# Two local-attention layers as one run of 16 tiles, each half's feed-forward inside the other half's tiles

## What was changed

The two layers become one run of 16 tiles (32 steps). The feed-forward of a half is cut into pieces that stand between the steps of the next four tiles: the shift and its statistics in step 9 of a group of eight, the norm in step 10, transposes in 11, the hidden units and the first output rows in 12, the last rows and the residual in 13. The hidden units are now of 256 tokens instead of 512. Only the feed-forward of the last half stands alone, after the tiles. Tiles 8 and 12 need the feed-forward of the group just done, so their head, and that of the two tiles behind each, can't run ahead: they are listed in RESTART with tile 0, and their heads stand together in the last steps of the tile before. There VectorE instead of GpSimd adds the two rotated products (`first_sum`). GpSimd now takes the power of the norms ahead of the sum. The probabilities of both steps of a tile are transposed into one bank. The last residual (`kept`) is added by halves. Cut to its core, in the order TensorE, GpSimd, VectorE (ScalarE's order follows the same places):

```diff
-        LOW_HEADS = (7, 8, 9, 10)
+        LATE = (("stream", 0), ("stream", 1), ("ff", 0), ("stream", 2), ("ff", 1), ("stream", 3), ("ff", 2), ("ff", 3))
+        NU = 2 * NT * DEPTH
+        RESTART = (0, 8, 12)
...
+        def headed(n, upto):
+            return n - n % HT in RESTART and n % HT <= upto
...
+                def turn_shifted(g):
+                    pe.wait_ge(s["xn_ready"], 2 * 8 + g + 1)
+                    pe.wait_ge(s["v3_ready"], HT * min(g + 2, 4))
+                    for k, t in enumerate(tiles(g % B)):
+                        last = pe.transpose(bank[6][:, k * P:(k + 1) * P], xn[:, t, :], ident)
+                    last.then_inc(s["xT_ps"], 1)
+                def hidden(g, i):
+                    h, c = divmod(i, CH3)
+                    n = 2 * CH3 * g + i
+                    if i == 0:
+                        pe.wait_ge(s["xlo_ready"], low_at("ff", g))
+                        pe.wait_ge(s["w3lo_ready"], 2 * (g // B) + 2)
+                    if i >= 2:
+                        pe.wait_ge(s["prod_ready"], n - 1)
+                    cols = slice((g % B) * S + h * 256, (g % B) * S + h * 256 + 256)
+                    for up in range(2):
+                        w_h, w_l = w3_parts(g // B, 4 * INNER + ((1 - up) * CH3 + c) * P, P)
+                        last = three(bank[3 + 3 * (i % 2)][:, up * 256:up * 256 + 256], w_h, w_l, x_hi[:, cols], x_lo[:, cols])
+                    last.then_inc(s["hid_ps"], 1)
+                def out_rows(g, h):
+                    layer = g // B
+                    if h == 0:
+                        if g == 0:
+                            pe.wait_ge(s["b2row_ready"], 1)
+                        pe.wait_ge(s["qkT_ready"], 2 * HT * min(g + 2, 4))
+                        pe.matmul(bank[5], ones3[:, :], b2row[:, layer, :].unsqueeze(1).to_broadcast([1, HT, P]),
+                                  start=True, stop=False)
+                    pe.wait_ge(s["prod_ready"], 2 * CH3 * g + CH3 * (h + 1))
+                    for k in (2 * h, 2 * h + 1):
+                        for c in range(CH3):
+                            last = pe.matmul(bank[5][:, k * P:(k + 1) * P], prod[:, c, k * P:(k + 1) * P],
+                                             wf[:, layer, INNER + c * P:INNER + (c + 1) * P],
+                                             start=False, stop=(k == HT - 1 and c == CH3 - 1))
+                    last.then_inc(s["out_ps"], 1)
+                def feed_forward(g):
+                    for i in range(4):
+                        hidden(g, i)
+                    out_rows(g, 0)
+                    hidden(g, 4)
+                    hidden(g, 5)
...
-                for u in range(2 * NT):
-                    t, odd = divmod(u, 2)
-                    if u + 1 < 2 * NT:
+                for u in range(NU):
+                    n, odd = divmod(u, 2)
+                    g, at = (u - 9) // 8, (u - 9) % 8 + 9
+                    fed = 0 <= g < 3
+                    restart = n + 1 if odd and n + 1 in RESTART else None
+                    if restart is None and u + 1 < NU:
                         sim(u + 1)
-                    if not odd and t + 2 < NT:
-                        proj(t + 2, 2)
-                    if u >= 1:
-                        pv(u - 1)
-                    if odd and t > 0:
-                        out3(t - 1)
-                    if not odd and 0 < t < NT - 1:
-                        turn_qk(t + 1, 0)
-                    turn_p(u)
                     if not odd:
-                        if t + 3 < NT:
-                            proj(t + 3, 0)
-                        if t + 1 < NT:
-                            turn_qk(t + 1, 1)
-                    elif t + 3 < NT:
-                        proj(t + 3, 1)
-                    if u == 11:
-                        shift(0)
-                    if u == 14:
-                        turn_x(8 + layer, jf, 0)
-                pv(2 * NT - 1)
-                def hid_w(e, c, up):
-                    return w3_parts(layer, 4 * INNER + ((1 - up) * CH3 + c) * P, P)
-                units = [(0, b, c) for b in range(B) for c in range(CH3)]
-                hidden3(layer, units, hid_w, 0)
-                hidden3(layer, units, hid_w, 1)
-                out3(NT - 1)
-                shift(1)
-                feed_forward3(layer, units, hid_w, 2)
-                if layer == 0:
-                    turn_stream(1, 0)
+                        turned = n + 1 < 2 * NT and n + 1 not in RESTART
+                        if n + 2 < 2 * NT and not headed(n + 2, 1):
+                            proj(n + 2, 2)
+                        if u >= 1:
+                            pv(u - 1)
+                        if turned:
+                            turn_qk(n + 1, 0)
+                        turn_p(u)
+                        if n + 3 < 2 * NT and not headed(n + 3, 2):
+                            proj(n + 3, 0)
+                        if turned:
+                            turn_qk(n + 1, 1)
+                        if n + 1 in RESTART:
+                            proj(n + 1, 0)
+                            out3(n - 1)
+                            proj(n + 1, 1)
+                        if fed and at == 12:
+                            feed_forward(g)
+                        continue
+                    pv(u - 1)
+                    if fed and at == 11:
+                        turn_shifted(g)
+                    if fed and at == 13:
+                        out_rows(g, 1)
+                    if restart is None:
+                        if n > 0:
+                            out3(n - 1)
+                        turn_p(u)
+                        if n + 3 < 2 * NT and not headed(n + 3, 2):
+                            proj(n + 3, 1)
+                    else:
+                        m = restart
+                        proj(m, 2)
+                        turn_p(u)
+                        proj(m + 1, 0)
+                        proj(m + 1, 1)
+                        turn_qk(m, 0)
+                        proj(m + 1, 2)
+                        turn_qk(m, 1)
+                        proj(m + 2, 0)
+                        sim(u + 1)
+                        proj(m + 2, 1)
+                    if fed and at == 9:
+                        shift(g)
+                    if fed and at == 13 and g < B:
+                        turn_stream(g + B)
+                pv(NU - 1)
+                out3(2 * NT - 1)
+                shift(3)
+                turn_shifted(3)
+                feed_forward(3)
+                out_rows(3, 1)
...
+                for n in range(2 * NT):
+                    if n % HT == 3 and n >= 7:
+                        norm(8 + (n - 7) // 8, ((n // HT + 1) % 2,))
+                    pool.wait_ge(s["ssq_ready"], n + 1)
+                    pool.tensor_tensor(rn[:, n % 2, :], ssq[:, n % 2, :], mhalf[:, 0:2 * LH], ALU.pow).then_inc(s["pool_rn"], 1)
+                    if n in RESTART:
+                        pool.wait_ge(s["first_sum"], RESTART.index(n) + 1)
+                    else:
                         pool.wait_ge(s["kr_ready"], n + 1)
-                        if t >= 2:
+                        if n >= 2:
                             pool.wait_ge(s["qkT_ps"], 2 * n - 2)
-                        pool.tensor_tensor(qk[:, t % 2, :, :], r1[:, :, :], r2[:, :, :], ALU.add).then_inc(s["qk_sum"], 1)
-                    pool.wait_ge(s["ssq_ready"], n + 1)
-                    pool.tensor_tensor(rn[:, t % 2, :], ssq[:, t % 2, :], mhalf[:, 0:2 * LH], ALU.pow).then_inc(s["pool_rn"], 1)
-                    if t == 0:
-                        pool.wait_ge(s["first_sum"], layer + 1)
-                    else:
-                        pool.wait_ge(s["qk_sum"], (NT - 1) * layer + t)
+                        pool.tensor_tensor(qk[:, n % 2, :, :], r1[:, :, :], r2[:, :, :], ALU.add).then_inc(s["qk_sum"], 1)
+                        pool.wait_ge(s["qk_sum"], pool_sums(n))
                     pool.wait_ge(s["pool_rn"], n + 1)
-                    both = qk[:, t % 2, :, :].rearrange("p w (h d) -> p (w h) d", h=LH)
-                    pool.tensor_tensor(both, both, rn[:, t % 2, :].unsqueeze(2).to_broadcast([P, 2 * LH, LD]), ALU.mult)\
+                    both = qk[:, n % 2, :, :].rearrange("p w (h d) -> p (w h) d", h=LH)
+                    pool.tensor_tensor(both, both, rn[:, n % 2, :].unsqueeze(2).to_broadcast([P, 2 * LH, LD]), ALU.mult)\
                         .then_inc(s["qk_ready"], 1)
-                norm(8 + layer, (0,))
-                if layer == 0:
-                    split_w3(1, 0)
-                    split_w3(1, 1)
-                norm(8 + layer, (1,))
-                if layer == 1:
-                    pool.wait_ge(s["xn_ready"], 2 * 9 + 2)
-                    pool.wait_ge(s["kept"], 2)
-                    pool.tensor_tensor(x[:, :, :], x[:, :, :], kept[:, :, :], ALU.add).then_inc(s["kept_added"], 1)
+                    if n == NT - 1:
```

(204 more changed lines are left out.)

396 lines of the change are left out of this document (192 added, 204 removed).

## The program it belongs to

```python
def shift_token(t):
    t1, t2 = jnp.split(t, 2, axis=-1)
    t2 = jnp.pad(t2, ((0, 0), (1, 0), (0, 0)))[:, :-1]
    return jnp.concatenate([t1, t2], axis=-1)

def _layer(x, wqkv, qs, ksc, wo, lg, lb, w1, b1, w2, b2):   # run twice
    h = shift_token(x)
    q, k, v = jnp.split(h @ wqkv, 3, axis=-1)               # 8 heads of 64
    q, k = rotary_xpos(l2norm(q) * qs, l2norm(k) * ksc)
    o = local_attention(q, k, v)      # windows of 64, each sees itself and the one before
    x = x + o @ wo
    h = shift_token(x)
    h = (h - mu) / jnp.sqrt(var + 1e-05) * lg + lb
    a, g = jnp.split(h @ w1 + b1, 2, axis=-1)
    return x + (a * jax.nn.gelu(g, approximate=False)) @ w2 + b2
```

## The kernel as it stood

| what | us |
|---|---|
| median of 3 runs (lowest, highest) | 873.32 (867.6, 876.68) |
| the profiled execution: its time, its span | 875.99, 874.2 |
| busy in the span: TensorE, VectorE, ScalarE, GpSimd | 651.1, 472.7, 349.8, 352.6 |
| chain that ended last: TensorE, VectorE, ScalarE, GpSimd | 48%, 17%, 9%, 7% |
| mean granted TensorE clock | 0.869 of full speed |

### One profiled run, no edit

The page is one execution under the profiler, slowest core; times in us unless marked ns, Lnnn a source line. Parts: engine busy times, 40 slices in busy tenths (PEclk is TensorE's granted clock), DMA queues, the critical chain, the costliest instruction groups (busy, mean ns, idle before and its releaser), DMA issues.

```text
span 874.2 us, 11642 instructions
## 1 busy us (share of the span) xinstructions
PE 651.1 (74%) x4149; PEld 549.5 (63%) x4149; DVE 472.7 (54%) x1222; ACT 349.8 (40%) x733; POOL 352.6 (40%) x324
## 2 busy tenths in 40 slices
PE   5787289737898777357699845986888667888767
PEld 4586189735795576245499734964777545667755
DVE  6784601317755423246233448757887635788643
ACT  2551066414643132022222124733666422667531
POOL 5100674636001666302755353216666201666301
PEclk9998599878998899658899986997999878899988
DMA  5040389530000466300688430111010000101000
GB/s 218 1 115 1 124 289 373 159 91 1 1 1 3 151 197 198 98 1 9 229 276 300 139 109 0 55 36 32 19 25 19 1 0 13 25 19 25 7 0 25
DMA packets 49858, 73.96 MB, mean 85 GB/s; under 512 B 4892, under 2 KB 35434, under 8 KB 49546
## 3 DMA queue, kind: packets, MB, share of 16 engines
q0 software_dynamic: 13344, 44.05, 15.0%
q1 hardware_dynamic: 36458, 29.17, 11.2%
HBM read 57.61 MB, written 11.93 MB: 80 GB/s over the span
## 4 chain that ended last, share of the span: by engine, by line
PE 48%; DVE 17%; issue 11%; ACT 9%; DMA 8%; POOL 7%; SPq 0%; DVEq 0%; POOLq 0%; ACTq 0%
PE ps L590 5%; PE ps L788 4%; PE ps L771 3%; PE ps L762 3%; PE ps L962 3%; PE ps L579 3%; DMA y_rows<-ysb 2%; PE ps L765 2%; POOL yg L1424 2%; DMA xsl<-xs_rows 2%; PE ps L507 2%; DVE e_sb L1670 2%; DVE mx L1667 2%; POOL xs_rows L1412 2%; DMA wring<-in_w,widx 2%
## 5 line engine op out<-in xcount | busy, mean ns | idle before, releaser
L1351 POOL TENSOR_TENSOR rstd<-ve,mhalf 128x4 f32<-128x4 f32 x20 | 20.5, 1026 | 254.2 <-DVE ve L1516 254.2
L1399 POOL DMA_INDIRECT wring<-in_w,widx x96 | 91.2, 950 | 56.6 <-PE ps L788 37.2
L788 PE MATMUL ps<-wring,prod 128*128 128x128 f32 (+1 forms) x484 | 70.2, 285 | 3.5 <-DVE prod L1899 2.2
L1899 DVE TENSOR_TENSOR prod<-gate,ps 128x384 f32<-128x384 f32 (+2 forms) x48 | 23.7, 493 | 79.4 <-ACT gate L1198 79.3
L788 PEld LDWEIGHTS ps<-wring,prod 128*128 128x128 f32 (+1 forms) x484 | 62.7, 199 | 5.8 <-DVE prod L1899 4.2
L590 PE MATMUL ps<-v_bd,pT 128*128 128x144 f32 x480 | 64.9, 292 | 1.6 <-ACT pT L1088 1.6
L590 PEld LDWEIGHTS ps<-v_bd,pT 128*128 128x128 f32 x480 | 62.3, 196 | 2.3 <-ACT pT L1088 2.3
L1907 DVE COPY ysb<-ps 128x128 f32<-128x128 f32 x96 | 26.0, 286 | 62.7 <-PE ps L788 53.9
L1462 POOL TENSOR_TENSOR rn<-ssq,mhalf 128x16 f32<-128x16 f32 x16 | 46.6, 2911 | 30.0 <-DVE ssq L2031 30.0
L1424 POOL DMA_INDIRECT yg<-y_rows,pos x40 | 38.0, 950 | 49.4 <-issue 45.7
L1460 POOL TENSOR_TENSOR qk<-r 128x1024 f32<-128x1024 f32 x14 | 33.0, 2354 | 52.5 <-DVE r L2020 52.5
(11 more groups left out here) (282 smaller groups left out, 1729.1 us busy)
## 6 DMA issues: line engine op xcount, KB each, us to landing
xsl<-xs_rows SPq DMA_DIRECT2D x20, 256.0 KB, 5.2
y_rows<-ysb SPq DMA_DIRECT2D x20, 256.0 KB, 3.8
v_mix<-v_all SPq DMA_DIRECT2D x28, 128.0 KB, 2.3
xs_rows<-xsl SPq DMA_DIRECT2D x8, 256.0 KB, 3.5
wring<-in_w,widx POOLq DMA_INDIRECT x96, 5.3
w_raw<-in_w SPq DMA_DIRECT2D x2, 768.0 KB, 4.7
ctx_rep<-in_ctx_rep SPq DMA_DIRECT2D x1, 1280.0 KB, 8.4
aw<-in_aw SPq DMA_DIRECT2D x1, 1024.0 KB, 10.5
```

The costliest lines, as they stand in the source:

```text
L788: last = pe.matmul(y_of(nb_), a, w[0:r, c0 + c * P:c0 + (c + 1) * P], start=(c == 0), stop=(c == CH[m] - 1))
L1399: pool.indirect_dma_start(w_slot(m, n)[:, 0:WIDTH[m]], None, w, bass.IndirectOffsetOnAxis(widx[:, b, j:j + 1], 0)).then_inc(s_w[n % RING[m ...
```

## Measured

The edit cost 0.82% of the run time.

The changed kernel took 880.75 us (median of 20 runs, 875.38 to 889.08), the kernel before 874.43 us (median of 20 runs, 867.6 to 880.75). The ratio is 1.0082 with a 95% interval of 1.0055 to 1.0108: 7 us slower, where a gain of 18 us was forecast.

A forecast was written before the change was run, and what follows sets the result against it. The prediction saw no full engine but a chain handed round all engines in program order. Seam -36, restart +9, two later feed-forwards +20 and end -11 summed to -18 us, giving 856 us, range 842 to 872.

The forecast's parts named there:

- a gain of 18 us: Whole kernel: seam -36, second restart +9, later feed-forwards +20, end -11, summing to -18 us.
- The seam saves 46 us: Between layers: 52 us to the next projection becomes some 6 us, so 46 us go; 15 us of head remain.
- A feed-forward costs 10 us inside tiles: Inside the tiles: each half's feed-forward adds 10 us, with norms and hand-overs in program order.
- the 8 us: TensorE's busy time for one half's feed-forward at full clock, from 21.31 us for both halves at clock 0.77.
- not in the sum: Forecast total for the whole kernel: -36 + 9 + 20 - 11 = -18 us.
- The second restart costs 9 us: Tile 12: restarting its head takes 21 us instead of a tile's 11, less some 2 us: +9.
- 6 and 15 us less 11 and 2: Tile 12: 6 us restart, 15 us head, less a tile's 11 us and 2 us for earlier steps without heads.
- The end saves 11 us: After the tiles: one half less of 23.56 us for two, -8, and about 3 us less of statistics.
- The way to end slower: Inserted feed-forwards cost about 17 us serial length, restarts 5 us more: +13, 886 us; chance 0.12 for slower by over 1%.

## Afterwards

### Why the prediction was wrong

The main cause: the time that the removed seam gave was spent again on the first layer's two feed-forwards inside the tiles and on one more restarted head. In the profiled runs, the way from the scores of the first layer's last tile to those of the second layer's first fell from 67.5 to 27.3 us, 40 us. That is some 20 us for each half's feed-forward when the two stand alone (an estimate, by subtraction). Inside the tiles of the other half a feed-forward still cost 15 to 16 us: the kernel without the second of the three ran 16.4 us faster, 15.5 us by the trace, and the steps around the first grew by 15.2 us. So only about a quarter of it was hidden. A second restarted head cost 8 to 12 us more (in kernels without the second feed-forward, 855.4 us with the head of tile 12 running ahead and 865.7 us with it restarted). Together that is 39 to 43 us, all that the seam gave; the steps that hold these three grew by 44.6 us in the trace. In the rest, the third feed-forward added 10.4 us, the end saved 7.5 us and the first tiles 4.6 us. The sum is a kernel that is 0.8% slower, 2.4 us in the two profiled executions.

- **The seam saves 46 us: the mechanism was right, the size 6 us off.** The restarted head was to begin 6 us after the last tile's scores and to need 15 us. It began 8.9 us after (701.39 less 692.53), since the residual, the transposes and the low part of the rows come first, and needed 18.4 us to its scores. Two waits in the program order made the second difference: TensorE stood 1.96 us for an addition between two projections, and VectorE 2.79 us for squares that ScalarE took after other work. With three orders changed, which takes these waits away, both seams were 3 us shorter.
- **A feed-forward costs 10 us inside tiles: this is the step that failed.** It was sized by TensorE's busy time, 8 us, and 2 us of hand-overs. With the second feed-forward left out, the steps around its place took 15.5 us less, with TensorE busy 11.6 us less (at a granted clock of 0.89 in both kernels): so the 8 us measured 11.6 and the 2 us 3.9. The 8 us were half of TensorE's 21.3 busy us in a stretch of the kernel before that was taken for both halves whole, but held only 24 of the 36 matmuls of their hidden units. Only 6.5 us of the second one's cost are its hidden units and first output rows, by the kernel that left these out (in an execution at a lower granted clock). The rest is in the steps around: the norm (3 us more in its step), transposes, split and bias row (1.7 us), output rows, residual and the next rows (2.5 us), shift and statistics and the seam after (1.7 us), by subtraction between the steps of the changed kernel and of the one without the second feed-forward. TensorE was busy for about 11 of the 14.6 us in the block's step; VectorE for 6.6, ScalarE for 9.1. The steps around were not full, but each engine goes through the pieces in program order, and the chain through a tile waits while they pass. That the order is the reason is argued from the trace; a finer interleaving wasn't tried.
- **The third feed-forward added 10.4 us, near the 10, in part by luck.** Its steps follow a restarted tile, which gives back 1.9 us: without the second feed-forward the same steps took 43.9 us behind the restart and 45.8 us without it, against 33.8 us in the kernel before, so 12 us by itself.
- **The first of the three had a price that was not in the sum at all.** VectorE's norm ran beside GpSimd's subtraction of the weights' low part. That step took 12.0 us; with the subtraction after the norm it took 7.5 us. The first feed-forward's 15.2 us have these 4.5 us in them; without them it adds 10.7 us in its row, and 2.5 us more of output rows, residual and next rows in the first step of the seam.
- **ScalarE's tables were left out of the sum.** The kernel before loads a table three times in the two layers, the changed one seven times, 1.28 us each. With Identity for Gelu in the inner feed-forwards, which takes six loads away, the kernel ran 3.7 us faster, with intervals that overlap, and the steps with the gates were 2.6 us shorter in the trace. So a third to a half of the six loads' 7.7 us was on the path.
- **The second restart costs 9 us: right**, against 8 to 12 us measured. The terms given for it, 6 and 15 us less 11 and 2, make 8 us and not 9.
- **The end saves 11 us: 7.5 us.** The end was priced as two halves in 23.6 us, of which one would go. But that stretch began after the first half's norm, its transposes and 12 of the 18 matmuls of its hidden units. One half alone takes 22.2 us from its norm; TensorE is busy for 12.6 of them, and its granted clock is 0.77, so part of the end runs at 1.2 GHz.
- **Unforeseen and on the good side:** the first eight steps took 42.4 instead of 47.0 us, and the gain lies in the first two of them (9.7 instead of 15.1 us). The order on GpSimd, the power ahead of the sum, changed there too; no run put it back alone, so the cause stays open.
- **The way to end slower was named** as serial lengths of 17 us and dearer restarts. For the first layer's two the first was nearly right with 15 to 16 us. It was given too small a chance (0.12): TensorE's slack in an inner tile, 11.0 less 9.3 us busy, is 1.7 us, or 6.8 us in the four tiles that take up a feed-forward, less than its busy time of 11.6 us.

### What to carry to other kernels

Work that is moved into a software-pipelined loop need not hide in it, though no engine is full: here some 5 of 20 us did. Size it by its whole serial length, with norms, transposes and residuals, and not by the busy time of one engine; and check that the stretch you read a price from holds the whole of the work. Count also what it splits: each dependency that stops heads from running ahead costs a restart (8 to 12 us here, for a tile of 11 us), and each feed-forward moved between the soft-max steps brought two table loads. What was overlapped with its own twin, like the two halves' feed-forwards here, loses that when the halves are parted: the way from the scores of the last tile's first step to the end took 41.0 us with one half behind it, and had taken 48.6 us with two.

### What the runs showed of the hardware

A VectorE instruction with one tensor in and one out, both f32 in SBUF (128x64), took 0.30 us alone and 3.20 us when it started during a GpSimd subtraction of 3.42 us; it ended just after it. The same operation reading PSUM took 0.33 us beside the same subtraction. With the subtraction moved behind the norm, the instruction took 0.30 us again.

The Trainium skill, page "SBUF — State Buffer", section "Who interferes with whom", says that `tensor_scalar` can, when its operands allow it, enter a two-port mode that shares a port pair with GpSimd, and that whichever is issued second is blocked for the whole instruction. The trace agrees: the stretched instructions started 0.15 and 0.27 us after GpSimd's and end with them, and the one that reads PSUM passes.

A table load on ScalarE is 1.28 us in all ten records of the two traces' local layers. Taking six away gave 3.7 us, with intervals that overlap. The Trainium skill, page "ScalarE: Activation LUTs", section "What ACT_TABLE_LOAD costs", states about 1283 ns for the load and about 2.66 us for a switch with the drain. The load agrees. A drain of that length does not show in the changed kernel's trace: the load at 684.63 us starts 0.02 us after the instruction before it (684.01 us, 0.60 us long), and the first gate 0.01 us after the load.

After TensorE had waited 6.4 us for the stretched norm, the eight matmuls of the attention's output rows behind it took 1.91 us where they take 1.06 us in an inner tile, and the granted clock from the scores of step 12 to those of step 13 was 0.74: the wait was followed by a stretch at the lower level, 1.2 GHz. With the subtraction moved, the wait there was 1.9 us and the same eight took 1.06 us. The eight in an inner tile, then behind the wait:

```profile
656.54 1.06 PE L947 MATMUL ps<-wf,oT 128*128 128x128 f32 x8
...
675.75 1.91 PE L947 MATMUL ps<-wf,oT 128*128 128x128 f32 x8
```
